# Last block's ranking and the previous batch's closing norm moved into the expert stage, masks in two parts, first gate products before the last transpose

### Which function is being tuned?

```python
x = x + _layernorm(_L0_attn_ref(_layernorm(x), ...))
x = x + _layernorm(_L0_ffn_ref(_layernorm(x), ...))

# in _L0_attn_ref: B=8, S=512, D=128, H=16, dh=8, HI=4, DI=64, TOPK=64, EK=2, E=4
idx_logits = jnp.einsum('bthd,bsd->bths', qI, kI)
idx_scores = jnp.einsum('bth,bths->bts', wI, jax.nn.relu(idx_logits))
idx_scores = jnp.where(causal[None], idx_scores, NEG)
_, topi = jax.lax.top_k(idx_scores, TOPK)          # 64 keys of each query
mask = allowed & causal[None]
scores = jnp.where(mask[:, None], scores, NEG)
attn = jax.nn.softmax(scores, axis=-1)
x = x + ao                                          # ao: attn @ v @ wo
h = jax.nn.gelu(jnp.einsum('btd,edh->beth', xn2, w1) + b1[None, :, None, :])
eo = jnp.einsum('beth,ehd->betd', h, w2) + b2[None, :, None, :]
out = x + jnp.einsum('bte,betd->btd', wdense, eo)   # 2 of 4 experts

# in _L0_ffn_ref: 8 experts of 336, each token takes the first sampled_k of them
y = jnp.einsum('bsi,hi->bsh', jax.nn.silu(g) * u, down_w[e])
out = out + scores[..., e:e + 1] * y
```

### Which lines change?

The last query block is ranked wholly in the expert stage: three rounds, the norm of b+2, two rounds, the first expert output, three rounds and the mask. The closing norm of b-1 goes there too: its statistics behind that mask, its power on GpSimd before the twelfth low part, its application behind the third expert output; `x2` is doubled for it. The masks are transposed in two parts, blocks 0 to 2 after step 7 (counted from 0) and block 3 after step 11, all through bank M0. At the end, `esel2` lies elsewhere in memory and is loaded earlier, ScalarE's copy of the down weights no longer waits for the last sum, their low part is made in three pieces within the first blocks, the first gate and up products are ahead of the transpose of the last expert sums, and the last closing norm is applied behind block 0's products on VectorE. The prologue's rounds are redistributed likewise.

```diff
-LAG1, NORM_AT, WT_AT, MASK_AT = 3, 2, 2, 6
+LAG1, NORM_AT, WT_AT = 3, 2, 2
+MASK_AT, LAST_MASK_AT, TAIL1_AT = 7, 11, 11
...
-        x2 = sb("x2", [P, NT, D])
+        x2 = sb("x2", [P, 2, NT, D])
... SyncE
-            sp.wait_ge(xmid_done.sem, NB)
+            sp.wait_ge(exp_ps.sem, exp_ps.at(NB - 1, NEXP))
             sp.dma_start(esel2[:, :, :], ...)
... GpSimd, body
-                if tail:
-                    power(rs, ve, NT, var1_ready, var1_ready.at(b - 1, 1), rstd1_ready)
                 for n in range(N1):
                     if front and n == NORM_AT:
                         power(rsx, vex, 2 * NT, var_ready, var_ready.at(b + 2, 1), rstd_ready)
+                    if tail and n == TAIL1_AT:
+                        power(rs, ve, NT, var1_ready, var1_ready.at(b - 1, 1), rstd1_ready)
... ScalarE, body
                     if ahead and n == MASK_AT + LAG1:
-                        masks_in(b + 1)
+                        masks_in(b + 1, range(NT - 1))
+                    if ahead and n == LAST_MASK_AT + LAG1:
+                        masks_in(b + 1, [NT - 1])
... ScalarE, after the bodies
-            act.wait_ge(down_done.sem, down_done.at(NB - 1, N1))
... VectorE
-            FIRST = [TOPK // 16] * (NT - 1) + [TOPK // 16 - 1]
+            FIRST = [TOPK // 16] * (NT - 1) + [0]
... VectorE, body
-                    if tail and g == 0:
-                        tail_stats(b - 1)
                     if ahead and g < G - 1:
                         pick(b + 1, g)
-                    if tail and g == 0:
-                        tail_out(b - 1)
...
-                    pick(b + 1, NT - 1)
+                    rounds(sc_sb[:, :], 3)
                 if front:
                     norm_apply(b + 2)
+                if ahead:
+                    rounds(sc_sb[:, :], 2)
                 expert_out(b, 0)
+                if ahead:
+                    pick(b + 1, NT - 1, 5)
+                if tail:
+                    tail_stats(b - 1)
                 if front:
                     norm_split(b + 2)
...
                 expert_out(b, 2)
+                if tail:
+                    tail_out(b - 1)
... VectorE, after the bodies
             tail_stats(NB - 1)
-            dve.wait_ge(weights2_hi.sem, 2 + len(thirds))
-            nc.vector.tensor_tensor(SPLIT2[2][3], stage2[:, 2, :], SPLIT2[2][2].bitcast(F32), ALU.subtract)\
-              .then_inc(weights2_lo.sem, 1)
-            tail_out(NB - 1)
-            dve.wait_ge(xmid_done.sem, NB)
+            def down_low(c):
+                cols = slice(N3 * D * c, N3 * D * (c + 1))
+                dve.wait_ge(weights2_hi.sem, 2 + len(thirds))
+                nc.vector.tensor_tensor(SPLIT2[2][3][:, cols], stage2[:, 2, cols], SPLIT2[2][2][:, cols].bitcast(F32), ALU.subtract)\
+                  .then_inc(weights2_lo.sem, 1)
... VectorE, blocks
+                    if not tail:
+                        if n == 0:
+                            tail_out(NB - 1)
+                        elif n <= 3:
+                            down_low(n - 1)
... TensorE, expert stage of a body
                     if ahead and n == MASK_AT:
-                        mask_transpose(b + 1)
+                        pe.wait_ge(se_ready.sem, se_ready.at(b, E1))
+                        mask_transpose(b + 1, range(NT - 1))
+                    if ahead and n == LAST_MASK_AT:
+                        mask_transpose(b + 1, [NT - 1])
... TensorE, blocks
-            expert_transpose(NB - 1)
...
                     gate_up(n)
+                    if not tail and n == 0:
+                        expert_transpose(NB - 1)
                     if n == first_of(spread_of(n)):
                         spread(spread_of(n))
                     if n >= LAG:
-                        if not tail and n == LAG:
-                            pe.wait_ge(weights2_lo.sem, 2 + len(thirds))
+                        if not tail and (n - LAG) % N3 == 0:
+                            pe.wait_ge(weights2_lo.sem, 2 + len(thirds) + (n - LAG) // N3)
```

More of the change, by code:

```diff
@@ L202, in build @@
         nm = sb("nm", [P, G, NT, R])
-        nmT = sb("nmT", [R, T], F32R)
         wi_sb = sb("wi_sb", [P, NT, HI])
@@ L219, in build @@
         h_lo = sb("h_lo", [P, HR, T], F32R)
+        nmT = h_lo[0:R, 0, :]
         ms = sb("ms", [P, NT])
@@ L260, in build @@
         yn = sb("yn", [P, NT, D])
-        esel2 = sb("esel2", [P, NS2, P], BF16)
         stats3 = sb("stats3", [P, NT, 6])
@@ L265, in build @@
         rs3 = sb("rs3", [P, NT])
+        unused = sb("unused", [P, 1392])
         gate_hi = sb("gate_hi", [P, N2, P], F32R)
@@ L269, in build @@
         up_lo = sb("up_lo", [P, N2, P], F32R)
+        esel2 = sb("esel2", [P, NS2, P], BF16)
         h2_hi = sb("h2_hi", [P, HR, T], F32R)
@@ L471, in values_in, with masks_in @@
                 nc.scalar.copy(v_aug[:, :, :, 0:DH], M1.rearrange("p (i h d) -> p i h d", i=NT, h=H)).then_inc(v_ready.sem, 1)
-            def masks_in(b):
-                for i in range(NT):
+            def masks_in(b, blocks):
+                for i in blocks:
                     act.wait_ge(badT_ps.sem, badT_ps.at(b, max(i, 2) + 1))
-                    src = (M, V)[i // 3][:, 1, :].bitcast(BF16)
+                    src = M0b
                     c = P * (i * (i + 1) // 2) if i < 3 else 0
@@ L538, in body @@
                 for i in range(NT):
-                    last = nc.scalar.activation(sq[:, i, :], x2[:, i, :], ACT.Square, scale=D ** -0.5, accum_out=ms[:, i:i + 1])
+                    last = nc.scalar.activation(sq[:, i, :], x2[:, b % 2, i, :], ACT.Square, scale=D ** -0.5, accum_out=ms[:, i:i + 1])
                 last.then_inc(ms_ready.sem, 1)
@@ L601, in _ @@
             index_keys(1)
-            masks_in(0)
+            masks_in(0, range(NT))
             body(0, False, True, True)
@@ L826, in add_experts @@
                 dve.wait_ge(ff_ps.sem, ff_ps.at(b, 1))
-                nc.vector.tensor_tensor(x2[:, :, :], x2[:, :, :], tiles(M0), ALU.add).then_inc(ff_added.sem, 1)
+                nc.vector.tensor_tensor(x2[:, b % 2, :, :], x2[:, b % 2, :, :], tiles(M0), ALU.add).then_inc(ff_added.sem, 1)
             def tail_stats(b):
                 dve.wait_ge(ff_added.sem, ff_added.at(b, 1))
-                variances(x2, stats, mv)
+                variances(x2[:, b % 2, :, :], stats, mv)
                 nc.vector.tensor_scalar(ve[:, :], mv[:, :, 1], LN_EPS, None, ALU.add).then_inc(var1_ready.sem, 1)
@@ L836, in tail_out @@
                 for i in range(NT):
-                    st.add(nc.vector.tensor_scalar(x2[:, i, :], x2[:, i, :], mv[:, i, 0:1], rs[:, i:i + 1],
+                    st.add(nc.vector.tensor_scalar(x2[:, b % 2, i, :], x2[:, b % 2, i, :], mv[:, i, 0:1], rs[:, i:i + 1],
                                                    ALU.subtract, ALU.mult))
                 st.done()
-                nc.vector.tensor_tensor(x_all[:, b, :, :], x_all[:, b, :, :], x2[:, :, :], ALU.add).then_inc(xmid_done.sem, 1)
+                nc.vector.tensor_tensor(x_all[:, b, :, :], x_all[:, b, :, :], x2[:, b % 2, :, :], ALU.add).then_inc(xmid_done.sem, 1)
             def front_stats(b, mean=mv, var=ve):
@@ L950, in body @@
                 dve.wait_ge(att_ps.sem, att_ps.at(b, 1))
-                nc.vector.tensor_tensor(x2[:, :, :], x1[:, :, :], tiles(M0), ALU.add).then_inc(x2_ready.sem, 1)
+                nc.vector.tensor_tensor(x2[:, b % 2, :, :], x1[:, :, :], tiles(M0), ALU.add).then_inc(x2_ready.sem, 1)
                 if ahead:
@@ L959, in body @@
                 for i in range(NT):
-                    last = nc.vector.tensor_scalar(xm[:, i, :], x2[:, i, :], rs[:, i:i + 1], None, ALU.mult)
+                    last = nc.vector.tensor_scalar(xm[:, i, :], x2[:, b % 2, i, :], rs[:, i:i + 1], None, ALU.mult)
                 last.then_inc(xm_ready.sem, 1)
@@ L1051, in _ @@
                 assemble(0, n)
+            rounds(sc_sb[:, :], 2)
             norm_split(1)
-            rounds(sc_sb[:, :], 2)
+            rounds(sc_sb[:, :], 3)
             index_weights(1)
@@ L1060, in _ @@
             index_keys(1)
-            pick(0, NT - 1, 4)
+            pick(0, NT - 1, 7)
             st.restart()
@@ L1167, in norm_transpose @@
                 pe.wait_ge(xn_ready.sem, xn_ready.at(b, 1))
[L1168 to L1171, removed]
+                if b >= 1:
+                    pe.wait_ge(split_done.sem, split_done.at(b - 1, NSPLIT))
                 transposed(M1, lambda i: xn[:, i, :], ident[:, :]).then_inc(xnT_ps.sem, 1)
@@ L1191, in index_logits @@
                 if i == 0:
-                    if b == 1:
-                        pe.wait_ge(badT_ready.sem, badT_ready.at(0, NT))
                     pe.wait_ge(split_done.sem, split_done.at(b, HI))
@@ L1213, in value_rows, with mask_transpose @@
                 token_rows(M1, WV, D).then_inc(v_ps.sem, 1)
[L1216 to L1223, removed]
+            def mask_transpose(b, blocks):
+                for i in blocks:
```

(16 more changed lines are left out.)

### Where does the old version spend its time?

The page is one execution under the profiler, slowest core; times in us unless marked ns, Lnnn a source line. Parts: engine busy times, 40 slices in busy tenths (PEclk is TensorE's granted clock), DMA queues, the critical chain, the costliest instruction groups (busy, mean ns, idle before and its releaser), DMA issues.

```text
span 1564.9 us, 21302 instructions
## 1 busy us (share of the span) xinstructions
PE 1363.6 (87%) x7281; PEld 920.4 (59%) x7360; DVE 1191.8 (76%) x2644; ACT 797.0 (51%) x1393; POOL 443.8 (28%) x355
## 2 busy tenths in 40 slices
PE   4378988998998999899899899888699999999997
PEld 3144664574475466466466556456477776767775
DVE  5878878878977987887887886636677877787785
ACT  3114654573574465465465456337355555555553
POOL 2000040050041032023005005005454554554554
PEclk9679999999999999999999999999799999999999
DMA  4000000000000000000000003000000000000000
GB/s 149 13 1 15 8 8 13 3 14 8 8 14 8 8 14 1 15 15 1 14 8 8 15 1 120 8 8 1 11 1 8 7 1 7 8 1 8 7 7 8
DMA packets 14955, 22.51 MB, mean 14 GB/s; under 512 B 7040, under 2 KB 7808, under 8 KB 14208
## 3 DMA queue, kind: packets, MB, share of 16 engines
q1 hardware_dynamic: 14848, 21.16, 4.5%
HBM read 10.39 MB, written 2.10 MB: 8 GB/s over the span
## 4 chain that ended last, share of the span: by engine, by line
PE 42%; DVE 35%; issue 7%; ACT 6%; DMA 4%; POOL 3%; SPq 2%; DVEq 0%; POOLq 0%; ACTq 0%
DVE nm L800 6%; DVE sc_sb L783 4%; PE S L1143 4%; DVE m L781 4%; PE S L1145 4%; PE S L1144 4%; PE S L1248 4%; PE S L1247 4%; DVE gu_sb L1097 3%; DVE sc_sb L769 3%; PE V L1143 3%; PE S L1280 3%; DVE hs_sb L1105 3%; PE S L1281 2%; POOL h_lo L397 2%
## 5 line engine op out<-in xcount | busy, mean ns | idle before, releaser
L420 POOL TENSOR_TENSOR h_lo<-hs_sb,h_hi 128x512 fp32r<-128x512 f32 x168 | 221.5, 1319 | 212.8 <-ACT h_hi L636 211.6
L493 ACT ACTIVATE scratch<-S 128x1024 f32<-128x1024 f32 (+3 forms) x256 | 174.5, 702 | 195.2 <-PE S L1281 192.3
L800 DVE TENSOR_REDUCE nm<-S 128x2 f32<-128x256 f32 (+3 forms) x256 | 201.4, 820 | 53.1 <-PE S L1248 50.9
L397 POOL TENSOR_TENSOR h_lo<-scratch,h_hi 128x512 fp32r<-128x512 f32 x128 | 165.9, 1308 | 133.1 <-ACT scratch L554 132.2
L1248 PE MATMUL S<-k_g,q_m 128*128 128x384 f32 (+3 forms) x512 | 185.9, 448 | 8.8 <-DVE nm L800 8.7
L1097 DVE TENSOR_TENSOR gu_sb<-sg_sb,S 128x512 f32<-128x512 f32 x168 | 114.8, 683 | 97.3 <-PE S L1145 59.7
L1247 PE MATMUL S<-bad,nbig 128*128 128x128 bf16 (+3 forms) x488 | 148.6, 318 | 41.7 <-DVE nm L800 19.8
L1281 PE MATMUL S<-q_m,k_g 128*128 128x256 f32 (+3 forms) x512 | 180.2, 430 | 0.0
L389 POOL TENSOR_TENSOR ve<-ms,rms_eps 128x4 f32<-128x4 f32 x8 | 1.6, 198 | 558.1 <-ACT aoT L539 558.1
L628 ACT ACTIVATE sg_sb<-S 128x512 f32<-128x512 f32 x168 | 100.3, 597 | 114.9 <-PE S L1145 114.1
L1280 PE MATMUL S<-badT,nbig 128*128 128x256 bf16 (+3 forms) x496 | 144.0, 306 | 12.8 <-DVE nm L800 7.4
(11 more groups left out here) (252 smaller groups left out, 3154.4 us busy)
## 6 DMA issues: line engine op xcount, KB each, us to landing
q_m<-q_g SPq DMA_DIRECT2D x128, 64.0 KB, 2.0
x_all<-in_x SPq DMA_DIRECT2D x8, 256.0 KB, 2.7
scratch<-in_w SPq DMA_DIRECT2D x2, 1024.0 KB, 5.9
q_m<-nmT SPq DMA_DIRECT2D x128, 2.0 KB, 1.7
out<-yout SPq DMA_DIRECT2D x8, 256.0 KB, 2.0
stage<-in_gate SPq DMA_DIRECT2D x1, 1344.0 KB, 5.9
stage<-in_up SPq DMA_DIRECT2D x1, 1344.0 KB, 8.7
stage<-in_down SPq DMA_DIRECT2D x1, 1344.0 KB, 12.6
```

The source lines that it names most:

```text
L397: nc.gpsimd.tensor_tensor(h_lo[:, n % HR, :], h_sb[:, n % HR, :], h_hi[:, n % HR, :].bitcast(F32), ALU.subtract).then_inc(lo_ready.sem, 1)
L420: nc.gpsimd.tensor_tensor(h2_lo[:, r, :], hs_sb[:, r, :], h2_hi[:, r, :].bitcast(F32), ALU.subtract).then_inc(lo2_ready.sem, 1)
L493: nc.scalar.activation(probs[:, e % 4, :, 0:w], S[:, 2 * p:2 * p + 2, 0:w], ACT.Exp, scale=SCALE)\
L800: nc.vector.tensor_reduce(nm[:, g, i, 2 * p:2 * p + 2], S[:, 2 * p:2 * p + 2, 0:n_i], AX.X, ALU.max, negate=True).then_inc(max_done.sem, 1)
```

### How long did it take before?

| what | value |
|---|---|
| median of three runs | 1572.02 us (1570.76 to 1572.73) |
| the profiled execution | 1566.88 us, span 1564.9 us, mean granted clock 0.965 |
| busy: PE, DVE, ACT, POOL | 1363.6, 1191.8, 797.0, 443.8 us |
| one step's low part on POOL in a body (L397) | 1308 ns |
| one maximum over the scores on DVE, mean (L781) | 494 ns |
| closing norm in body 4: statistics (L682, L685, L832) | 624.87 to 626.35 us |
| closing norm in body 4: application (L837, L840) | 629.33 to 631.16 us |

### What was predicted before the run?

It took VectorE as busy without a break in the attention's last head group and TensorE as back to back in the expert stage from 587 us. 1572 + 5 - 8.5 - 2 - 1 = 1565.5 us, range 1554 to 1574.

### Faster or slower?

New time over old: 1.013, so slower.

The changed kernel takes 1591.39 us (median of four runs, 1590.05 to 1592.11), the kernel before 1571.39 us beside it: a ratio of 1.013, interval 1.0115 to 1.0145. The profiled spans are 1589.1 and 1564.9 us.

A forecast was written before the change was run, and what follows sets the result against it.

The forecast's parts named there:

- the bodies: Expert and attention stages together: the bodies between them lose some 5 us.
- the clock: Change of stage: less idle time spares TensorE some stretch at a lower granted clock, 2 us gained.
- the change of stage: Chain holding the first gate product goes nearly whole: about 10 us gained, about 1.5 back in the first four blocks.
- the prologue: Start of the kernel: 1 us gained from the earlier start of batch 1.
- The power's wait: Expert stage: GpSimd's power, released about 593.7, delays the twelfth sum 1.9 us in five bodies, about 9.5 us.
- The application: Expert stage, VectorE: applying the closing norm there; the prediction named no price for it.
- Bodies 6 and 7: Expert stages: the 1.9 us loss was counted only in the five bodies that have all three flags.
- The three rounds in the attention: Last head group: 4.5 us of VectorE rounds move away, only about 0.6 us per body gained, some 4 over seven.
- the zero forecast for that: First head group: taking out 3.3 us of closing norm gains zero, as it stood before idle time and a DMA.
- The prediction's first reading: Trace of the kernel before: bodies 4 and 5 start about 123 us apart.

### Why was the prediction wrong?

**The main cause.** The change made the kernel 20 us slower because the closing norm was put into the expert stage, at two places where TensorE then waits for it. Putting only that norm back gave 1559.6 us, against 1591.4 us for the changed kernel and 1571.4 us for the kernel before. In the two traces, 34.0 us apart, 21.6 of this lie in the expert stages of bodies 1 to 5, 4.1 in those of bodies 6 and 7, and 6.2 in the attention stages, where the granted clock differs. In bodies 1 to 5 the stage from the attention's addition to the expert addition grew from 54.1 to 58.0 us. Of these, 2.2 us come from GpSimd's power: it stands before the twelfth low part in an in-order queue and waits for VectorE's statistics, behind eight rounds of ranking; moved before the sixteenth low part, the stage took 55.8 us. And 1.8 us come from the application on VectorE, ahead of the last two projections and the last expert output; moved to the next body's first head group, the stage took 56.3 us. With both moved it took 54.1 us.

**The sum as a whole.** The terms forecast for the bodies, the clock, the change of stage and the prologue come to 6 us less; the trace has 24.2 more. Of the 30 us between them, 12.0 are in the expert stages of bodies 1 to 5, 5.2 in those of bodies 6 and 7, 8.1 in the attention stages, 3.0 ahead of the first body's attention addition and 1.9 behind the last expert addition.

**The power's wait: forecast right.** The prediction said that the power would be released at about 593.7 and that the twelfth sum would start near 596.0 instead of 594.12, 1.9 us late. Body 3's stage starts 11.90 us later in the kernel after; less that, the trace has 593.63 for the power and 595.92 for the sum, 1.80 us late. It was a sum over VectorE's instructions in program order, with durations of the kernel before. With what follows the sum, the power's place cost 2.20 us of the stage; with three of the eight rounds of ranking back in the attention it cost 0.3.

**The application: the step that failed.** The prediction priced the closing norm's new place by the power alone, "1.9 us more, in the five bodies", 9.5 us in all, and gave the application no price, as though it filled idle time. It is 1.8 us of work by its old place and took 2.8 in the new one. In the kernel before, VectorE's idle time ahead of the three instructions that now stand behind it (the last two projections and the last expert output) was 0.73 + 0.19 = 0.92 us. That leaves 0.9 us by the old duration, which could have been read from the timeline of before, and 1.9 by the new one; with the application alone moved out, the stage was 1.76 us shorter. So the stages of bodies 1 to 5 cost 21.5 us in the trace and not 9.5: five times 3.94 are 19.7, the rest is two stages at a granted clock of 0.97. Such a fall inside the stage came only in kernels that had the application there, in 5 of 15 of these stages in three traces, and in none of 25 in the five traces without it.

**Bodies 6 and 7: left out.** They were counted as free, for want of the next batch's front work. The trace has 1.8 and 3.4 us. In body 7 the power stands ahead of a low part as well, and the application takes 3.08 us for its first four instructions beside GpSimd's low parts. With the norm back the stages took 49.2 and 50.2 us instead of 51.2 and 52.3; before they had taken 49.4 and 48.8. The 1.4 us left in body 7 are not the norm's: with the change of stage undone as well it took 48.4.

**The three rounds in the attention: right in size, and then lost.** The prediction gave 4.5 us of moved VectorE work only 0.6 us a body, because the step behind it waits for a transpose anyway. At full clock the stage went from 70.36 to 69.81 us. It took 69.81 with the closing norm in its first head group and without it, so the zero forecast for that was right, too. But the sum of 4 us over the kernel did not come. In the changed kernel the attention stages are 4.1 us longer in sum: those of bodies 2 to 6 all have a granted clock of 0.98 and take 71.2 to 71.4 us, where before two of the five had 0.98 (71.7) and three 1.00 (70.4 to 70.8). The fall lies in the first 8 us behind the expert addition, where the windows of 4 us have 0.78 and 0.79 in the kernel after (628 to 636) and 0.72 and 0.85 in the kernel before (from 360.98). A mean of 0.78 over 4 us is a mixture of the two levels, 2.4 and 1.2 GHz.

TensorE's stops at the power and at the application stand ahead of it in the kernel after, with 2.07 and 2.73 us busy of 4. But they aren't shown to be its cause, and the counts speak against them as the only one. Of the same five stages, two had the fall in the kernel before, which has neither stop, and three with the norm back. It was one with the application alone moved out, the power's stop still there, and four with the power alone moved later. The Trainium skill, TensorE: Matmul & The Clock Gate, HAM oscillation — how this bites in real kernels, tells of waits in a loop that return TensorE to the low level each time. Here the fall came with these stops and without them. What decides whether a stage has it stays open.

**The change of stage: right in the way and near in size.** The prediction expected 10 us less 1.5 given back, 8.5. From the last expert addition to the end the kernel after is 8.6 us shorter than the kernel before; 1.4 us went into the stage ahead of it (body 7, above). With the norm back, undoing the change of stage as well cost 9.7 us by the runs. In their traces 4.8 us of it lie behind the last attention addition, and half of the rest in an attention stage that the edit doesn't touch, at another granted clock. So how much of the 9.7 the change of stage earned was not separated from the clock. In detail the first block's high part came 12.0 us earlier against the last expert addition (3.57 behind it instead of 15.55), and 3.4 were given back, more than the 1.5 expected, as VectorE does the application, the statistics and the three low pieces between the first blocks' products. The further 2 us expected from the clock did not come on top: the 8.6 us hold whatever the clock gave there.

**The prologue: wrong way.** It was to give 1 us, and in the trace the first attention addition comes 2.0 us later (181.9 instead of 179.9). VectorE's first maximum over the scores, which TensorE waits for, starts at 104.50 instead of 101.12. The redistributed rounds are not shown as the cause. In the kernels with the same prologue that addition came at 180.2 to 182.5, and with the three rounds put back at 181.8.

**What stays open.** The attention stage of body 1 is 1.95 us longer than before, at a granted clock of 0.93 against 0.98. It was long, too, with only the power later (74.4 us) and with both moves (74.5), and 72.3 with the whole norm back. What lowers the clock there was not separated. The prediction's first reading, bodies 4 and 5 about 123 us apart, is 124.4 by their closing norms; nothing rests on it.

### What carries over to other kernels?

Work moved into a busy stage costs what its place costs, not what it adds to an engine's load: for each piece take the idle time in front of the next instructions of that engine that others wait for, here 0.92 us against 2.7. A small instruction that waits for another engine belongs, on an in-order engine, behind whatever that engine's own queue must deliver soon; one constant, four steps later, was worth 12 us. Put a price on every part of a moved group (statistics, power, application), on each engine that has one. And before a fallen clock is laid to a new stop, look whether the kernel before has the same fall in the same place: here it had.

### What was unexpected of the hardware?

The application's first four instructions on VectorE (128 x 128, one tensor and two scalars per row) took 1.11 us in the first head group, where GpSimd was idle, and 2.09 us in the expert stage, where a low part of GpSimd of 1.29 us began 0.05 us before them (615.29 and 615.34); in body 7, beside two low parts, 3.08 us. The addition behind it, with both inputs in SBUF, took 0.69 us alone and 1.64 us in the first feed-forward block, beside a GpSimd low part. The Trainium skill, SBUF — State Buffer, Who interferes with whom, says that VectorE and GpSimd share a port pair, that an instruction of VectorE with two SBUF inputs contends with GpSimd's reads for it and one in a two-port mode with GpSimd, and that whichever comes first holds the pair for its whole instruction while the other stands still. The lengthening by 0.98 us, with 1.24 us of the neighbour left to run, agrees with that in kind; the low part itself took its usual 1.29 us. By these durations it is about half of the application's price, taken against the 0.92 us of idle time (2.8 - 0.92 = 1.9 us with it, 1.8 - 0.92 = 0.9 without); no run separated the halves.
